# Routing tail of an attention + mixture-of-experts kernel: one-hots in two halves, a scan for the experts' ends, token words ahead of the tables

## The chip, the cores and the metric

One core of a Trainium2 chip. The metric is the device time of one execution in microseconds (us). The kernel before was run three times; the profile is of one further execution.

## The reference

Two layers are added to `x` (4 x 512 tokens, 512 wide). The first is an adjacency from a context (similarities, a top-30% threshold per row, a sigmoid) applied to the layer norm of `x`. The second, around whose start the change lies, routes each token to two of eight experts whose weights are rounded to -1, 0, 1 and whose activations are rounded to 8 bits:

```python
logits = x @ router_w.T
probs = jax.nn.softmax(logits, axis=-1)
top_w, top_i = jax.lax.top_k(probs, TOP_K)            # TOP_K = 2, E = 8
top_w = top_w / jnp.sum(top_w, axis=-1, keepdims=True)
combine = jnp.sum(top_w[..., None] * jax.nn.one_hot(top_i, E, dtype=x.dtype), axis=1)
for e in range(E):
    y_e = expert_ffn(x, gate_w[e], up_w[e], down_w[e])   # bitlinear: quantised x @ quantised w.T
    out = out + combine[:, e:e + 1] * y_e
```

## The kernel before

The first layer runs on the 16 tiles of 128 tokens (TT = 16), while the 24 expert matrices are loaded, scaled, rounded and clipped beside it. The routed part then works on 39 tiles (TILES) of 128 (token, expert) rows, sorted by expert, each expert's rows padded to whole tiles.

Between the two lies the routing tail, a serial stretch that begins when the chosen experts are known (`s_choice`):

- PE counts, with triangular and all-one matrices, how many earlier rows chose each expert (`rank_bank`, `s_rank`).
- DVE turns the counts into the number of tiles of each expert, sums these over the experts in three doubling steps (L1205 to L1213, each a copy and an add on at most 8 numbers) and gets for each of the 32 (token tile, choice) columns (PAIRED = 32) a slot: a tile number and a place in it (L1229 to L1234).
- DVE makes one-hots of them: `tile_hot` (39 x 32), `token_hot` (2 x 39 x 32) and `place_hot` (128 x 32 numbers in each partition, L1236 to L1239), and then raises `s_hot`.
- PE multiplies `place_hot` and `token_hot` column by column, 32 matmuls accumulating into one bank (L633), and raises `s_places`. The result says which token stands at which place of which tile.
- DVE makes `tile_tokens` of it (L1266 to L1269, the "token words": the indices of the gathers) and raises `s_tokens` (L1270).
- `rows_made(b)` (L1197, on DVE) clips the quantised token rows of batch b; ScalarE made them just before. SP stores each batch to `token_rows` in HBM (L410). POOL gathers rows by `tile_tokens` (L493), and its gathers wait for `s_tokens` and for all four stores.
- The tables (L1247 to L1261, on DVE): expert of each tile (`tab`, `tab_i`) and one packed word for each pair of tiles (`pair_words`). They end in `s_tables`. PE waits for `s_tables` and then loads 18 words of `pair_words` into its sequencer's registers (L692), since its 18 unrolled loop bodies take weight addresses from them. Behind that, in PE's order: `rows_T(0)`, `rows_T(1)` (transposes of gathered rows, L651), one word of `tab_i` (L645), `gate_up(0)` (L667), `rows_T(2)`, `gate_up(1)`, `act_T(0)` (L677), and then the loop over tiles 2 to 37.

After the token words DVE does the last weight work (two roundings L945, three clips L951, constants by tile L1326 to L1328) and then begins its part of the tiles: `rows_in` (L1278, L1281), `product` (L1286, expert tile times squared relu) and `quantise` (L1293 to L1303). ScalarE copies the transposes (L850) and makes relu and square (L826, L830); it has the rounding of matrix 21 (L738) ahead of the first copy. `gate_up(1)` waits for `product(0, 0)`, and so on: two products per tile.

DVE's order before and around the change is that of the program; every engine runs in its own order, and waits are on semaphores. `chain` marks DVE instructions and waits for them before a reader.

Of the kernel before, what the change touches and what calls it, by code (L numbers as in the profile page):

```python
# [19 lines left out]
P = 128  # L20
# [33 lines left out]
def build(nc, x, ctxT, wqT, wkT, gamma, routerT, gateT, upT, downT, out):  # L54
    B, N, H = x.shape
    D = wqT.shape[0]
    E = routerT.shape[-1]
# [15 lines left out]
    TILES = T * TOPK // P + E - 1  # L73

    ROW = H // 2 + 5
    SCALE, CHOSEN, WEIGHTS = H // 2, H // 2 + 1, H // 2 + 3
    PAIRED = TT * TOPK
    MATS = 3
    FIRST_KEPT = 2
# [19 lines left out]
    with ctx:  # L99
# [3 lines left out]
        def sem(name):  # L103
            return ctx.enter_context(nc.semaphore(name))

        bank = [ctx.enter_context(nc.psum_tensor(f"bank{i}", [P, 512], F32)) for i in range(8)]
# [10 lines left out]
        ones_f = sb("ones_f", [P, P])  # L117
# [20 lines left out]
        tile_tokens = sb("tile_tokens", [P, TILES], I32)  # L138
        one_based = sb("one_based", [P, 1])
        spare_row = sb("spare_row", [P, 1])  # L140
        first_token = sb("first_token", [P, PAIRED], BF16)
        tile_wide = sb("tile_wide", [P, TILES, PAIRED], BF16)
        place_wide = sb("place_wide", [P, P, PAIRED], BF16)
# [5 lines left out]
        ends = sb("ends", [P, 3, E])  # L149
# [137 lines left out]
        s_rows_stored = sem("token_rows_stored")  # L287
        s_hot = sem("one_hots_made")
        s_places = sem("tokens_placed")
        s_abs = sem("abs_sums")  # L290
# [161 lines left out]
        def _(pool):  # L452
# [51 lines left out]

            SOONER = 6
            for i in range(SOONER):
                gather(i)
            for b in range(B):
                pool.wait_ge(s_x1_stored[b], 16)
            for i in range(TILES):  # L510
# [6 lines left out]
        def _(pe):  # L517
# [112 lines left out]
            last.then_inc(s_rank, 1)  # L630
            pe.wait_ge(s_hot, 1)
            for n in range(PAIRED):
                last = nc.tensor.matmul(bank[2][:, 0:2 * TILES], place_hot[:, :, n],  # L633
                                        token_hot[:, :, :, n].rearrange("p w i -> p (w i)"),
                                        start=(n == 0), stop=(n == PAIRED - 1))
# [237 lines left out]
        def _(dve):  # L873
# [319 lines left out]
            def rows_made(b):  # L1193

                dve.wait_ge(s_quant, RT * b + RT)
                tiles = slice(RT * b, RT * b + RT)
                V.tensor_scalar(xq[:, tiles, 0:H], xq_i[:, tiles, 0:H], 127.0, -128.0,  # L1197
                                ALU.min, ALU.max).then_inc(s_rows_made, 1)

            dve.wait_ge(s_rank, 1)  # L1200
            rows, tiles, end = bank[1][:, TT * E:TT * E + E], ends[:, 0, :], ends[:, 2, :]
            chain(V.tensor_scalar(ends_i[:, 1, :], rows, 1.0, float(P - 1), ALU.max, ALU.add))
            chain(V.tensor_scalar(ends_i[:, 0, :], ends_i[:, 1, :], 7, None, ALU.arith_shift_right))
            chain(V.tensor_copy(tiles, ends_i[:, 0, :]))
            chain.note(V.tensor_copy(ends[:, 1, :], tiles))  # L1205
            chain.note(V.tensor_copy(ends[:, 2, :], tiles))
            chain.settle()
            src, dst = 1, 2
            for step in (1, 2, 4):
                chain.note(V.tensor_copy(ends[:, dst, 0:step], ends[:, src, 0:step]))  # L1210
                chain(V.tensor_tensor(ends[:, dst, step:E], ends[:, src, step:E], ends[:, src, 0:E - step], ALU.add))
                src, dst = dst, src
            end = ends[:, src, :]  # L1213
            chain(V.tensor_tensor(first_row[:, :], end, tiles, ALU.subtract))
# [9 lines left out]
            chain.settle()  # L1224
            rows_made(0)
            rows_made(1)
            slot, place_i, tile_i = (slots[:, n, :] for n in range(3))
# [6 lines left out]
            chain(V.tensor_copy(tile_of[:, :], tile_i))  # L1234
            each = lambda v, n: v.unsqueeze(1).to_broadcast([P, n, PAIRED])
            chain(V.tensor_tensor(tile_hot[:, :, :], tile_wide[:, :, :], each(tile_of[:, :], TILES), ALU.is_equal))  # L1236
            chain.note(V.tensor_scalar(token_hot[:, 0, :, :], tile_hot[:, :, :], one_based[:, :], None, ALU.mult))
            chain.note(V.tensor_tensor(token_hot[:, 1, :, :], tile_hot[:, :, :], each(first_token[:, :], TILES), ALU.mult))
            chain.note(V.tensor_tensor(place_hot[:, :, :], place_wide[:, :, :], each(place_in[:, :], P), ALU.is_equal))  # L1239
            chain.settle()  # L1240
            V.engine_nop().then_inc(s_hot, 1)
            rows_made(2)
            rows_made(3)
            for b in range(B):
# [17 lines left out]


            dve.wait_ge(s_places, 1)
            low_part, token_1 = token_parts[:, 0, :], token_parts[:, 1, :]
            chain(V.tensor_copy(low_part, bank[2][:, 0:TILES]))  # L1266
            chain(V.tensor_tensor(token_1, bank[2][:, TILES:2 * TILES], low_part, ALU.add))
            chain(V.tensor_scalar(low_part, token_1, 0.0, spare_row[:, :], ALU.is_equal, ALU.mult))
            chain(V.scalar_tensor_tensor(tile_tokens[:, :], token_1, -1.0, low_part, ALU.add, ALU.add))  # L1269
            V.engine_nop().then_inc(s_tokens, 1)  # L1270

# [122 lines left out]
```

## Time and profile before

| | |
|---|---|
| median of three runs | 526.06 us (521.16 to 527.73) |
| profiled execution | 524.02 us, its span 522.3 us |
| PE busy | 346.1 us (66%) |
| DVE busy | 441.4 us (85%) |
| ScalarE busy | 355.1 us (68%) |
| POOL busy | 133.9 us (26%) |
| granted TensorE clock, mean | 0.826 |

The span is from the first to the last instruction on the core. The routing tail runs from about 242 us to about 268 us of it, the routed tiles from there to the end.

### The profile page before, as it was taken

How to read it: one execution, taken by the hardware profiler on the slowest of the kernel's cores; microseconds unless marked ns; L12 is line 12 of the kernel's file. 1: busy time of each engine (PE TensorE's matmuls, PEld its weight loads, DVE VectorE, ACT ScalarE, POOL GpSimd, SP SyncE). 2: the span in 40 equal slices, each digit the busy share in tenths (PEclk: the TensorE clock that was granted, in tenths of full speed). 3: DMA queues.
4: the chain of work that ended last, by engine and by line, in shares of the span. 5: the costliest groups of instructions: out<-in, count | busy, mean ns of one | idle time of the engine just before them, and what ended most of it. 6: DMA issues, size and time to landing. Idle time of an engine off the chain costs nothing.

```text
span 522.3 us, 7802 instructions
## 1 busy us (share of the span) xinstructions
PE 346.1 (66%) x1940; PEld 193.5 (37%) x1940; DVE 441.4 (85%) x1045; ACT 355.1 (68%) x424; POOL 133.9 (26%) x118
## 2 busy tenths in 40 slices
PE   5920000000288696961358999999999999999970
PEld 2410000000155464751324555444544555555430
DVE  5889997989799999988898888888878888888850
ACT  3689295655785958758646777767767777777740
POOL 6000100000010000000061434445444554554231
PEclk9975555555598888985559999999999999999995
DMA  6999999999949978350419966757765545444323
GB/s 188 379 429 345 380 376 402 408 408 407 398 168 424 418 285 334 105 219 1 164 45 387 337 151 175 163 116 205 212 169 121 85 69 83 70 65 76 44 41 40
DMA packets 24661, 116.10 MB, mean 222 GB/s; under 512 B 2929, under 2 KB 5233, under 8 KB 17713
## 3 DMA queue, kind: packets, MB, share of 16 engines
q1 hardware_dynamic: 12288, 76.74, 38.9%
q0 software_dynamic: 10224, 34.71, 26.9%
q10 hardware_dynamic: 2112, 4.19, 2.2%
q8 instruction: 20, 0.33, 0.3%
q14 instruction: 17, 0.13, 0.1%
HBM read 79.81 MB, written 35.83 MB: 221 GB/s over the span
## 4 chain that ended last, share of the span: by engine, by line
PE 35%; DVE 23%; issue 14%; DMA 13%; ACT 8%; POOL 4%; DVEq 0%; POOLq 0%; SPq 0%; ACTq 0%
PE bank L667 16%; PE bank L687 8%; DMA rounded_weights<-w_out 6%; DVE arena L1018 5%; ACT w_junk L731 3%; DMA arena<-x_in 3%; PE bank L565 3%; DVE w_out L945 3%; POOL arena L493 3%; DVE w_out L951 2%; DMA out<-arena,tile_tokens 2%; PE bank L677 2%; POOL out L501 1%; PE bank L588 1%; PE bank L596 1%
## 5 line engine op out<-in xcount | busy, mean ns | idle before, releaser
L667 PE MATMUL bank<-arena_w,arena 128*128 x624 | 142.9, 383 | 1.5 <-issue 1.3
L501 POOL DMA_INDIRECT out<-arena,tile_tokens x39 | 69.2, 1774 | 119.2 <-DMA out<-arena,tile_tokens 105.9
L731 ACT ACTIVATE w_junk<-arena_w 128x4096 int8<-128x4096 f32 x24 | 86.7, 3612 | 6.5 <-DMA arena_w<-upT_in 5.8
L667 PEld LDWEIGHTS bank<-arena_w,arena 128*128 128x128 bf16 x624 | 60.1, 99 | 68.2 <-issue 5.4
L532 PE MATMUL bank<-abs_part,ones_f 128*128 128x1 f32 (+2 forms) x36 | 9.4, 330 | 102.5 <-DVE wscale L939 58.0
L687 PE MATMUL bank<-arena_w,arena 128*128 x312 | 73.7, 379 | 1.4 <-ACT arena L836 1.3
L826 ACT ACTIVATE arena<-bank 128x512 f32<-128x512 f32 x78 | 46.7, 598 | 39.2 <-PE bank L667 39.2
L1286 DVE TENSOR_TENSOR arena<-bank,arena 128x512 f32<-128x512 f32 x78 | 53.6, 688 | 23.1 <-ACT arena L830 22.9
L493 POOL DMA_INDIRECT arena<-token_rows,tile_tokens x39 | 45.3, 1161 | 83.2 <-DMA token_rows<-arena 63.6
L484 POOL DMA_DIRECT2D rounded_weights<-w_out x18 | 10.3, 576 | 177.6 <-DVE w_out L951 177.4
L1293 DVE TENSOR_REDUCE arena<-arena 128x1 f32<-128x1024 f32 x39 | 47.6, 1220 | 4.0
L830 ACT ACTIVATE arena<-arena 128x512 f32<-128x512 f32 x78 | 49.2, 631 | 2.5
L738 ACT ACTIVATE w_out<-arena_w,wscale 128x4096 int16<-128x4096 f32 x7 | 26.0, 3709 | 34.2 <-DVE wscale L939 34.2
L532 PEld LDWEIGHTS bank<-abs_part,ones_f 128*128 128x128 f32 x36 | 8.2, 284 | 104.8 <-issue 64.9
L1018 DVE TENSOR_SCALAR_CACHE_REDUCE arena<-arena_w,now 128x512 f32<-128x512 f32 x64 | 44.2, 743 | 0.1
L844 ACT ACTIVATE arena<-bank,arena 128x512 f32<-128x512 f32 x39 | 26.8, 687 | 22.7 <-DMA out<-arena,tile_tokens 17.6
L836 ACT COPY arena<-bank 128x1024 bf16<-128x1024 bf16 x39 | 38.8, 995 | 2.1 <-PE bank L677 2.1
L687 PEld LDWEIGHTS bank<-arena_w,arena 128*128 128x128 bf16 x312 | 29.1, 98 | 29.5 <-issue 2.2
L1297 DVE TENSOR_SCALAR arena<-arena 128x1024 f32<-128x1024 f32 x39 | 30.5, 781 | 1.4
L945 DVE TENSOR_SCALAR w_out<-arena_w,wscale 128x4096 int16<-128x4096 f32 x11 | 25.9, 2352 | 5.2 <-DMA rounded_weights<-w_out 4.7
L1300 DVE TENSOR_SCALAR arena<-arena 128x1024 bf16<-128x1024 f32 x39 | 27.1, 696 | 2.2
L565 PE MATMUL bank<-arena 128*128 128x512 f32 x32 | 24.1, 864 | 7.1 <-ACT arena L770 7.1
(218 smaller groups left out, 584.7 us busy)
## 6 DMA issues: line engine op xcount, KB each, us to landing
rounded_weights<-w_out POOLq DMA_DIRECT2D x18, 1024.0 KB, 10.5
arena_w<-gateT_in SPq DMA_DIRECT2D x8, 2048.0 KB, 12.0
arena_w<-upT_in SPq DMA_DIRECT2D x8, 2048.0 KB, 9.9
arena_w<-downT_in SPq DMA_DIRECT2D x8, 2048.0 KB, 12.3
arena_w<-rounded_weights SPq DMA_DIRECT2D x12, 1024.0 KB, 7.5
arena_w<-rounded_weights SPq DMA_DIRECT2D x12, 512.0 KB
arena<-x_in SPq DMA_DIRECT2D x4, 1024.0 KB, 7.4
out<-arena ACTq DMA_DIRECT2D x4, 1024.0 KB, 8.5
```

What stands on the lines that cost most here:

```text
L493: pool.indirect_dma_start(xr_f[i % ROWS_AHEAD], None, rows_dram[:, :], bass.IndirectOffsetOnAxis(ap=tile_tokens[:, i:i + 1], axis=0)).then ...
L501: pool.indirect_dma_start(sums[:, :], bass.IndirectOffsetOnAxis(ap=tile_tokens[:, i:i + 1], axis=0), y_sb[i % 2], None, compute_op=ALU.add ...
L565: last = nc.tensor.matmul(bank[2 + t][:, :], diag[b % 2][:, t, :], x_all[:, b * RT + t, :], start=True, stop=False)
L667: last = nc.tensor.matmul(bank[2 * hf + m][:, :], xT[par][:, k, :], slot_w[:, bass.ds(at + (m * WLEN + k * I + hf * 512), 512)], start=(k ...
L687: last = nc.tensor.matmul(bank[6 + par][:, :], aT[par][:, k, :], slot_w[:, bass.ds(at + (2 * WLEN + k * H), H)], start=(k == 0), stop=(k = ...
L731: nc.scalar.activation(w_junk[:, :], stage[stage_of[n]], ACT.Abs, accum_out=abs_part[:, n:n + 1]).then_inc(s_abs, 1)
L826: nc.scalar.activation(relu_sb[hf], bank[2 * hf][:, :], ACT.Relu).then_inc(s_act_order, 1)
L830: nc.scalar.activation(sq_sb[hf], relu_sb[hf], ACT.Square).then_inc(s_sq, 1)
L945: V.tensor_scalar(rounded_int(n), stage[stage_of[n]], wscale[:, n:n + 1], 1.0, ALU.mult, ALU.min).then_inc(s_w8[stage_of[n]], 1)
L1018: chain.note(V.tensor_scalar(junk[i % RT], sim[:, i, :], now[:, 0, i:i + 1], None, ALU.is_gt, ALU.add, accum_out=now[:, 1, i:i + 1]))
L1286: V.tensor_tensor(act_sb[:, hf * 512:(hf + 1) * 512], bank[2 * hf + 1][:, :], sq_sb[hf], ALU.mult).then_inc(s_act, 1)
L1293: chain(V.tensor_reduce(top, act_sb, AX.X, ALU.max, apply_absolute_value=True))
```

## The change

Five edits, all in the routing tail:

- The one-hots are made in two halves of 16 columns (HALF), with the clips `rows_made(1)` to `rows_made(3)` between the halves; `rows_made(0)` goes ahead of the wait for the ranks. PE's 32 matmuls wait for the first half, and from the 17th on for the second.
- The sum over the experts is one `tensor_tensor_scan`.
- The token words are made directly behind the one-hots, and the tables behind them.
- The waits for the stores of x1 stand ahead of POOL's first gathers, no longer behind the first six.
- Within a half `place_hot` is made before the two parts of `token_hot`, whose own increment replaces a separate no-operation.

```diff
             SOONER = 6
+            for b in range(B):
+                pool.wait_ge(s_x1_stored[b], 16)
             for i in range(SOONER):
                 gather(i)
-            for b in range(B):
-                pool.wait_ge(s_x1_stored[b], 16)
...
-            pe.wait_ge(s_hot, 1)
             for n in range(PAIRED):
+                if n % HALF == 0:
+                    pe.wait_ge(s_hot, n // HALF + 1)
...
+            rows_made(0)
             dve.wait_ge(s_rank, 1)
...
-            chain.note(V.tensor_copy(ends[:, 1, :], tiles))
-            chain.note(V.tensor_copy(ends[:, 2, :], tiles))
-            chain.settle()
-            src, dst = 1, 2
-            for step in (1, 2, 4):
-                chain.note(V.tensor_copy(ends[:, dst, 0:step], ends[:, src, 0:step]))
-                chain(V.tensor_tensor(ends[:, dst, step:E], ends[:, src, step:E], ends[:, src, 0:E - step], ALU.add))
-                src, dst = dst, src
-            end = ends[:, src, :]
+            chain(V.tensor_tensor_scan(end, ones_f[:, 0:E], tiles, 0.0, ALU.mult, ALU.add))
...
-            rows_made(0)
-            rows_made(1)
...
-            each = lambda v, n: v.unsqueeze(1).to_broadcast([P, n, PAIRED])
-            chain(V.tensor_tensor(tile_hot[:, :, :], tile_wide[:, :, :], each(tile_of[:, :], TILES), ALU.is_equal))
-            chain.note(V.tensor_scalar(token_hot[:, 0, :, :], tile_hot[:, :, :], one_based[:, :], None, ALU.mult))
-            chain.note(V.tensor_tensor(token_hot[:, 1, :, :], tile_hot[:, :, :], each(first_token[:, :], TILES), ALU.mult))
-            chain.note(V.tensor_tensor(place_hot[:, :, :], place_wide[:, :, :], each(place_in[:, :], P), ALU.is_equal))
-            chain.settle()
-            V.engine_nop().then_inc(s_hot, 1)
-            rows_made(2)
-            rows_made(3)
+            each = lambda v, n: v.unsqueeze(1).to_broadcast([P, n, HALF])
+            halves = [slice(u * HALF, u * HALF + HALF) for u in range(2)]
+            for u, h in enumerate(halves):
+                if u:
+                    for b in range(1, B):
+                        rows_made(b)
+                chain.note(V.tensor_tensor(tile_hot[:, :, h], tile_wide[:, :, h], each(tile_of[:, h], TILES), ALU.is_equal))
+                V.tensor_tensor(place_hot[:, :, h], place_wide[:, :, h], each(place_in[:, h], P),
+                                ALU.is_equal).then_inc(s_hot_order, 1)
+                chain.settle()
+                V.tensor_scalar(token_hot[:, 0, :, h], tile_hot[:, :, h], one_based[:, :], None,
+                                ALU.mult).then_inc(s_hot_order, 1)
+                V.tensor_tensor(token_hot[:, 1, :, h], tile_hot[:, :, h], each(first_token[:, h], TILES),
+                                ALU.mult).then_inc(s_hot, 1)
+            dve.wait_ge(s_places, 1)
+            low_part, token_1 = token_parts[:, 0, :], token_parts[:, 1, :]
...
+            V.scalar_tensor_tensor(tile_tokens[:, :], token_1, -1.0, low_part, ALU.add, ALU.add).then_inc(s_tokens, 1)
+
             for b in range(B):
                 dve.wait_ge(s_x1_stored[b], 16)
...
             V.engine_nop().then_inc(s_tables, 1)
-
-            dve.wait_ge(s_places, 1)
...
-            V.engine_nop().then_inc(s_tokens, 1)
```

How the instructions stand, first on DVE around the one-hots. `w_out` is the buffer that holds slots and one-hots, `arena` the token rows. Before:

```order
L1233 CAST w_out<-w_out 128x32
L1234 CAST w_out<-w_out 128x32
L1236 TENSOR_TENSOR w_out<-tile_wide,w_out 128x1248
L1237 TENSOR_SCALAR w_out<-w_out,one_based 128x1248
L1238 TENSOR_TENSOR w_out<-w_out,first_token 128x1248
L1239 TENSOR_TENSOR w_out<-place_wide,w_out 128x4096
L1241 ISA
L1197 TENSOR_SCALAR arena<-arena 128x4x512 x2
L1247 CAST ends_i<-ends 128x8
```

The same place in the change:

```order
L1227 CAST w_out<-w_out 128x32
L1228 CAST w_out<-w_out 128x32
L1235 TENSOR_TENSOR w_out<-tile_wide,w_out 128x39x16
L1236 TENSOR_TENSOR w_out<-place_wide,w_out 128x128x16
L1239 TENSOR_SCALAR w_out<-w_out,one_based 128x39x16
L1241 TENSOR_TENSOR w_out<-w_out,first_token 128x39x16
L1200 TENSOR_SCALAR arena<-arena 128x4x512 x3
L1235 TENSOR_TENSOR w_out<-tile_wide,w_out 128x39x16
L1236 TENSOR_TENSOR w_out<-place_wide,w_out 128x128x16
L1239 TENSOR_SCALAR w_out<-w_out,one_based 128x39x16
L1241 TENSOR_TENSOR w_out<-w_out,first_token 128x39x16
```

Four instructions became eight of half the size, in runs of 16 numbers, and three clips moved between the halves.

Second, on DVE, the end of the tables and the token words (the COPY from `bank` is the first that needs PE's result). Before:

```order
L1260 ISA pair_words<-pair_words 128x36
L1258 TENSOR_SCALAR pair_words<-slot_of 128x18
L1260 ISA pair_words<-pair_words 128x36
L1261 ISA
L1266 COPY w_out<-bank 128x39
L1267 TENSOR_TENSOR w_out<-bank,w_out 128x39
L1268 TENSOR_SCALAR w_out<-w_out,spare_row 128x39
L1269 SCALAR_TENSOR_TENSOR tile_tokens<-w_out 128x39
L1270 ISA
```

In the change, from the end of the second half of the one-hots:

```order
L1241 TENSOR_TENSOR w_out<-w_out,first_token 128x39x16
L1245 COPY w_out<-bank 128x39
L1246 TENSOR_TENSOR w_out<-bank,w_out 128x39
L1247 TENSOR_SCALAR w_out<-w_out,spare_row 128x39
L1248 SCALAR_TENSOR_TENSOR tile_tokens<-w_out 128x39
L1253 CAST ends_i<-ends 128x8
L1254 TENSOR_TENSOR arena<-iota_t,ends 128x39x7
L1256 TENSOR_REDUCE tab<-arena 128x39
L1257 CAST tab_i<-tab 128x39
```

The twelve table instructions stood ahead of the wait for PE and now stand behind it and behind the four of the token words.

Third, on PE, from the matmuls on the one-hots to the first transposes, with the waits. Before:

```order
L633 MATMUL bank<-w_out 128x78 [waits one_hots_made]
L633 MATMUL bank<-w_out 128x78 x31
L532 MATMUL bank<-abs_part,ones_f 128x3 [waits weight_scales,abs_sums]
L692 TENSOR_LOAD pair_words [waits tile_tables]
L692 ISA x36
L651 MATMUL bank<-ident_b,arena 128x128 [waits routed_transpose_copied,routed_rows_in0]
```

The same in the change:

```order
L636 MATMUL bank<-w_out 128x78 [waits one_hots_made]
L636 MATMUL bank<-w_out 128x78 x15
L636 MATMUL bank<-w_out 128x78 [waits one_hots_made]
L636 MATMUL bank<-w_out 128x78 x15
L535 MATMUL bank<-abs_part,ones_f 128x3 [waits weight_scales,abs_sums]
L695 TENSOR_LOAD pair_words [waits tile_tables]
L695 ISA x36
L654 MATMUL bank<-ident_b,arena 128x128 [waits routed_transpose_copied,routed_rows_in0]
```

The 32 matmuls have a second wait in the middle; what stands behind the wait for the tables is unchanged.

## Rows read from the trace of the kernel before

**Rows 1.** Busy time of each engine in a stretch, whole core: PE, PEld, DVE, ACT, POOL, clock, DMA.

```profile
290.00:340.00 50.00, 49.97 (x312) 25.71 (x311) 42.17 (x102) 38.36 (x60) 20.80 (x15) 1.00 0.74 196
```

**Rows 2.** The chain that ended last: start us, us, what.

```profile
255.43 5.03 DMA token_rows<-arena
...
261.31 2.57 POOL arena L493
...
284.57 0.62 PE bank L677 x8
```

**Rows 3.** Line 493, its instruction at 261.3 us: issue to landing of the first gather.

```profile
DMA to landing us min/median/max: 4.4/4.4/4.4
```

**Rows 4.** PE's sequencer, lines 692 and 645: ns min/median/max, first and last start us.

```profile
L692 PEldq FUSED_REGOPS  x18: 146/146/165, 260.2 to 265.0; - x18
L692 PEldq SEQ_ASSERT  x18: 18/18/28, 260.4 to 265.3; - x18
L692 PEldq TENSOR_LOAD <-pair_words x1: 1795/1795/1795, 258.3 to 258.3; - x1
...
L645 PEldq TENSOR_LOAD <-tab_i x2: 313/317/321, 267.2 to 270.5; - x2
```

**Rows 5.** Timeline, PE: start us, us, line and operation, count, idle before and releaser.

```profile
254.18 4.88 PE L633 MATMUL bank<-w_out 128*128 128x78 bf16 x32 [10.01 <-DVEq L1241]
...
265.73 0.61 PE L651 MATMUL bank<-ident_b,arena 128*128 128x128 bf16 x4 [6.37 <-DMA arena<-token_rows,tile_tokens]
267.22 0.61 PE L651 MATMUL bank<-ident_b,arena 128*128 128x128 bf16 x4 [0.88 <-DMA arena<-token_rows,tile_tokens]
268.30 5.47 PE L667 MATMUL bank<-arena_w,arena 128*128 x16 [0.48 <-issue]
...
274.25 3.62 PE L667 MATMUL bank<-arena_w,arena 128*128 x16 [0.26 <-issue]
```

**Rows 6.** Timeline, DVE, from the ranks to the token words.

```profile
244.20 0.17 DVE L1202 TENSOR_SCALAR ends_i<-bank 128x8 int32<-128x8 f32 x1 [0.80 <-PE bank L628]
...
244.81 0.17 DVE L1205 COPY ends<-ends 128x8 f32<-128x8 f32 x1
...
245.89 0.17 DVE L1214 TENSOR_TENSOR first_row<-ends 128x8 f32<-128x8 f32 x1
...
247.66 1.29 DVE L1197 TENSOR_SCALAR arena<-arena 128x2048 bf16<-128x2048 int16 x2
...
249.76 0.81 DVE L1236 TENSOR_TENSOR w_out<-tile_wide,w_out 128x1248 bf16<-128x1248 bf16 x1
250.60 0.55 DVE L1237 TENSOR_SCALAR w_out<-w_out,one_based 128x1248 bf16<-128x1248 bf16 x1
...
251.78 2.28 DVE L1239 TENSOR_TENSOR w_out<-place_wide,w_out 128x4096 bf16<-128x4096 bf16 x1
...
255.31 0.17 DVE L1247 CAST ends_i<-ends 128x8 int32<-128x8 f32 x1
...
259.09 0.20 DVE L1266 COPY w_out<-bank 128x39 f32<-128x39 f32 x1 [0.87 <-PE bank L633]
...
259.83 0.20 DVE L1269 SCALAR_TENSOR_TENSOR tile_tokens<-w_out 128x39 int32<-128x39 f32 x1
```

**Rows 7.** Timeline, ScalarE, around the first copy of a transpose.

```profile
260.62 3.71 ACT L738 ACTIVATE arena_w<-arena_w,wscale 128x4096 int16<-128x4096 f32 x1 [4.80 <-DVE wscale L939]
266.37 0.59 ACT L850 COPY arena<-bank 128x512 bf16<-128x512 bf16 x1 [2.05 <-PE bank L651]
```

**Rows 8.** Timeline, DVE, at the first routed tile.

```profile
272.82 0.22 DVE L1278 SCALAR_TENSOR_TENSOR arena<-arena,tab 128x2 f32<-128x2 f32 x1 [0.24 <-DVE arena_w L951]
...
275.10 0.69 DVE L1286 TENSOR_TENSOR arena<-bank,arena 128x512 f32<-128x512 f32 x1 [0.92 <-ACT arena L830]
```

**Rows 9.** Stretches of PE alone: busy us (instructions), granted clock, DMA share, GB/s.

```profile
271.00:272.00 1.00, 1.00 (x4) 0.50 0.52 134
272.00:273.00 1.00, 1.00 (x6) 0.97 0.06 16
```

More of the change, by code:

```diff
@@ L77, in build @@
     PAIRED = TT * TOPK
+    HALF = PAIRED // 2
     MATS = 3
@@ L288, in build @@
         s_hot = sem("one_hots_made")
+        s_hot_order = sem("one_hots_order")
         s_places = sem("tokens_placed")
@@ L1234, in _ @@
             chain(V.tensor_copy(tile_of[:, :], tile_i))
-            each = lambda v, n: v.unsqueeze(1).to_broadcast([P, n, PAIRED])
-            chain(V.tensor_tensor(tile_hot[:, :, :], tile_wide[:, :, :], each(tile_of[:, :], TILES), ALU.is_equal))
-            chain.note(V.tensor_scalar(token_hot[:, 0, :, :], tile_hot[:, :, :], one_based[:, :], None, ALU.mult))
-            chain.note(V.tensor_tensor(token_hot[:, 1, :, :], tile_hot[:, :, :], each(first_token[:, :], TILES), ALU.mult))
-            chain.note(V.tensor_tensor(place_hot[:, :, :], place_wide[:, :, :], each(place_in[:, :], P), ALU.is_equal))
-            chain.settle()
-            V.engine_nop().then_inc(s_hot, 1)
-            rows_made(2)
-            rows_made(3)
+            each = lambda v, n: v.unsqueeze(1).to_broadcast([P, n, HALF])
[14 more added lines that the diff above has]
+            low_part, token_1 = token_parts[:, 0, :], token_parts[:, 1, :]
+            chain(V.tensor_copy(low_part, bank[2][:, 0:TILES]))
+            chain(V.tensor_tensor(token_1, bank[2][:, TILES:2 * TILES], low_part, ALU.add))
+            chain(V.tensor_scalar(low_part, token_1, 0.0, spare_row[:, :], ALU.is_equal, ALU.mult))
+            V.scalar_tensor_tensor(tile_tokens[:, :], token_1, -1.0, low_part, ALU.add, ALU.add).then_inc(s_tokens, 1)
             for b in range(B):
@@ L1261, in _ @@
             V.engine_nop().then_inc(s_tables, 1)
-            dve.wait_ge(s_places, 1)
[L1265 to L1269, printed above, removed]
-            V.engine_nop().then_inc(s_tokens, 1)
             def rows_in(i, par, at):
```

## The prediction, made before the changed kernel was run

> **What bounds the kernel now.** I read the stretches first. From 290 us on PE is busy nearly all the time at the full clock [rows 1], so the routed tiles are bound by PE, and the change, which touches nothing in them, can only move the time at which they start. Next the chain that ended last: it enters PE's steady run at 284.57 us and before that follows DVE through the first two tiles, back over the first gate/up products to a gather of POOL and the stores of the token rows [rows 2]. Read alone, this says: store and gather earlier, and win. But a chain shows one releaser at each step, so I looked for what else was due at the same moment.
>
> Two things are. PE's first transpose starts at 265.73, released by the gather [rows 5], which was issued at 261.31 and landed 4.4 later [rows 2, 3]. PE's sequencer, however, had itself only just come free: when the tables were ready, at 258.3, it began to load 18 words (1.80 us) and unpacked them, one every 0.28 us, until 265.3 [rows 4]. That is 7.0 us of work that cannot start before the tables end, and it had only 0.4 us of slack. The other one is DVE: it finishes its weight work at 272.6 and starts on tile 0 at once; in the first tile it idles only 0.92 us, before the second product at 275.10 [rows 8].
>
> So the start of the tiles has three feeders: the gather, the tables (through PE's registers) and DVE's weight work. The change makes the first earlier and moves the second behind it.
>
> **The change part by part.** Times are of the profiled execution.
>
> *Ahead of the ranks.* `rows_made(0)` costs about 0.65 (1.29 for two) and now lies in the 0.80 in which DVE waits for PE's ranks [rows 6]: hidden. If ScalarE's rows were late it would show, but two such clips ran without an idle gap at 247.66. So nothing.
>
> *The scan.* What it replaces runs from 244.81 to 245.89, 1.08. No row shows a scan. An instruction on 8 numbers takes 0.17 and the next dependent one follows after 0.20 (244.20 to 244.81 is three) [rows 6]. I take 0.21, since its 8 numbers put it nearest to these; the ends are 0.17 and 1.08 (no gain). Saved: 0.87.
>
> *The clips out of the way.* Two are gone from ahead of the slots: 1.29 less the 0.08 by which one instruction overlaps the next, 1.21. The one-hots so begin at 249.76 - 0.87 - 1.21 = 247.68.
>
> *The halves.* Whole, the two on tiles take 0.81 each, the multiplication by a scalar 0.55 and the one on places 2.28 [rows 6]. From 1248 numbers in 0.81 and 4096 in 2.28, a number costs 0.00052 and an instruction 0.15. Half of each is then 0.48, 0.38, 0.48 and 1.22; with 0.08 of overlap at each and no wait left that isn't covered, a half takes 2.24 until the next instruction and 2.32 until it is done. The first is done at 250.0. Three clips follow (1.83), so the second begins at 251.75 and is done at 254.07. Before, all of it was done at 251.78 + 2.28 = 254.06. The three clips (1.83) and some 0.26 of fixed costs eat the 2.08 that was saved: **the last one-hot is no earlier**. The stretch without a row is that each run is now 16 numbers instead of one long one. Bounds: 2.24 as worked out, or one number a cycle, which for the three two-input instructions adds 0.33 + 1.07 + 0.33 = 1.7 per half. I take the first; the row of the whole is of the same operation and type.
>
> The Trainium skill ("VectorE: DVE Perf Modes", section "What auto-detection actually checks") makes two numbers a cycle depend on 16-bit types and a step of 1, not on the length of a run. By it the halves keep the rate of the rows and the sum stands; were the rate lost, the sum would be 3.4 higher. No row of before has such short runs.
>
> *PE's matmuls.* 32 take from 254.18 to DVE's release at 259.09, 4.91 [rows 5, 6]. The first 16 now run beside the clips, from 250.0; the other 16 need 2.46, to 256.6. DVE has nothing left to do from 254.1 to 256.6: the clips and the tables that filled this time stand elsewhere now.
>
> *Token words, then tables.* The words take 259.09 to 260.03, 0.94; they are now ready at 257.5 instead of 260.03. The tables took from 255.31 to 258.3 (the release of PE's load [rows 4]), 2.97; they now run from 257.5 to 260.5. So `s_tables` comes **2.2 later**.
>
> *Stores and gathers.* The last clip is done at 251.8 instead of 255.4, so the last store lands (5.03 [rows 2]) at 256.9; three stores now follow each other closely, and I allow 1.5 more for that. With the words at 257.5, POOL's first gather starts by 259.3 and lands by 263.7. The waits for x1's stores were over long before. This edit costs nothing; x1 was stored before the ranks began, and if it were not, the gathers would be late by that much.
>
> *PE's registers.* Behind the wait for the tables on PE stand the load, the unpacking and then everything of the routed tiles. 260.5 + 7.0 = 267.5. The gathers have landed by then: the registers are what PE waits for. The first transpose is at 267.6 instead of 265.73. ScalarE copies it 0.64 after its start and for 0.59 [rows 7]; its rounding (3.71) now starts near 261.0 and is over by 264.8, clear of it. So the second transpose starts at 268.9, and `gate_up(0)` 1.08 behind it as before (267.22 to 268.30 [rows 5]): at 269.95 instead of 268.30, **1.65 later**. Bounds: if the long load at 258.3 was long only because PE was still at work, and would take the 0.32 of the one-word load [rows 4], the shift falls to 0.2. I take 1.8, since 18 words at 0.09 on top of 0.2 fit both rows.
>
> *DVE.* Its weight work starts 0.5 later (tables end at 260.5 against words at 260.03) and ends 0.5 later, at 273.1. Both products of tile 0 wait for PE and ScalarE, which are 1.65 later, so this is covered; the products move by 1.65, and everything to 284.57 with them.
>
> *Clock.* `gate_up(0)` took 5.47 because the clock was 0.50 (1.2 GHz) until 272 us, after a long stretch with little of PE's work, and full (2.4 GHz) from there [rows 9]. I keep 5.47. All 16 at the full clock take 3.62, as `gate_up(1)` [rows 5]; all at half of it some 7.2, twice as much. So -1.9 to +1.7 hangs on when the clock rises.
>
> **Sum.** +1.65, that is 524.02 + 1.7 = 525.7 for an execution like the profiled one. The median of the three runs is 2.0 above the profiled execution, and from it the sum is 527.8. I take the middle, 526.8.
>
> **The rivals.**
> *The gather was the gate (faster).* If PE's registers don't hold the transposes up, the tiles could start some 2 us sooner. Then DVE decides: it is 0.5 later, and only the 0.92 of idle time before 275.10 can go, so the gain is 0.92 - 0.5 = 0.4: 523.6, or 525.6 from the median. For it: the profile names the gather as the releaser. Against: the unpacking rows end 0.4 before it. It decides if the first transpose starts before 265.3.
> *Short runs are slow (slower still).* Each half costs 1.7 more and both lie ahead of the tables: 1.65 + 3.4 = 5.1, 529.1, or 531.1. Against: the type and the operation are unchanged. It decides from the first microsecond of the halves.
> *It comes out even.* The registers gate, but the clock rises early in `gate_up(0)` or the load is short: 0.2 to -0.4, about 524. For it: 1.65 is no larger than what the clock can give.
>
> **How the numbers follow.** Forecast, tiles start 1 to 3 later: 0.70. Gather the gate: 0.12. Short runs slow: 0.07. Even: 0.11. The likeliest gives 526.8. The three runs lie 6.6 us apart, more than any of these cases: low 522.5 (the faster rival on a low run), high 530.5 (the forecast with a cold clock on a high run, without all of the slow halves). A measurement of this kernel can tell about 2%, 10.5 us, from no change. No case reaches that, so within 2% gets 0.97, slower 0.02, faster 0.01.
>
> **What would show it.** Right, if after the change: the last one-hot is done near 254.1; DVE idles about 2.5 us between it and the token words; the token words are ready 2 to 2.5 us sooner, and the gathers with them; PE's 18-word load starts 2.2 later, and the first transpose follows its last unpacking, with the gather long landed; DVE now idles before tile 0's first product. Wrong, if the load or the unpacking is much shorter, if the halves take over 2.6 each, or if the first transpose is earlier than 265.7.

## The result

The changed kernel took 530.25 us (median of six, 527.43 to 532.57) beside 526.89 us of the kernel before (six, 521.16 to 535.33): a ratio of 1.0093, 95% interval 1.0048 to 1.0138. It is slower, by less than the 2% that counts as a change here. Two later comparisons of the same two kernels gave 1.0039 (0.9997 to 1.0081) and 1.0003 (0.9965 to 1.0042); the mean of the three is 1.0045, 2.4 us. Medians here are of all executions, while ratios and their intervals leave out, as slow ones, those more than 1.5% above the fastest of their kernel.

The profiled execution took 530.77 us, its span 529.0 against 522.3. That is 6.7 more, far above 2.4, so the first thing to do is to cut the span where the change lies. I take as marks the first DVE instruction that reads the ranks (before: L1202, after: L1206), and PE's eight transposes of tile 1's activations, with which its steady run begins [rows 2].

DVE after, from the ranks to tile 0's products (start us, us, instruction, idle before and releaser; [rows 6, 8] before):

```profile
242.78 0.17 DVE L1206 TENSOR_SCALAR ends_i<-bank 128x8 int32<-128x8 f32 x1 [0.20 <-PE bank L630]
...
246.27 0.48 DVE L1235 TENSOR_TENSOR w_out<-tile_wide,w_out 128x624 bf16<-128x624 bf16 x1
246.67 1.22 DVE L1236 TENSOR_TENSOR w_out<-place_wide,w_out 128x2048 bf16<-128x2048 bf16 x1
...
248.48 1.89 DVE L1200 TENSOR_SCALAR arena<-arena 128x2048 bf16<-128x2048 int16 x3
...
252.11 0.47 DVE L1241 TENSOR_TENSOR w_out<-w_out,first_token 128x624 bf16<-128x624 bf16 x1
255.23 0.20 DVE L1245 COPY w_out<-bank 128x39 f32<-128x39 f32 x1 [2.65 <-PE bank L636]
...
255.98 0.20 DVE L1248 SCALAR_TENSOR_TENSOR tile_tokens<-w_out 128x39 int32<-128x39 f32 x1
...
259.67 2.50 DVE L948 TENSOR_SCALAR arena_w<-arena_w,wscale 128x4096 int16<-128x4096 f32 x1
...
273.69 0.69 DVE L1284 TENSOR_TENSOR arena<-bank,arena 128x512 f32<-128x512 f32 x1 [1.36 <-ACT arena L833]
...
276.26 0.69 DVE L1284 TENSOR_TENSOR arena<-bank,arena 128x512 f32<-128x512 f32 x1 [1.62 <-ACT arena L833]
```

PE's sequencer after, line 695 (line 692 before [rows 4]):

```profile
L695 PEldq FUSED_REGOPS  x18: 146/146/165, 261.0 to 265.9; - x18
L695 PEldq SEQ_ASSERT  x18: 18/18/28, 261.3 to 266.1; - x18
L695 PEldq TENSOR_LOAD <-pair_words x1: 1795/1795/1795, 259.2 to 259.2; - x1
```

PE after, timeline [rows 5 before]:

```profile
248.62 2.52 PE L636 MATMUL bank<-w_out 128*128 128x78 bf16 x16 [5.88 <-DVE w_out L1241]
252.64 2.56 PE L636 MATMUL bank<-w_out 128*128 128x78 bf16 x16 [1.50 <-DVE w_out L1241]
...
266.32 0.58 PE L654 MATMUL bank<-ident_b,arena 128*128 128x128 bf16 x4 [10.82 <-issue]
267.67 0.59 PE L654 MATMUL bank<-ident_b,arena 128*128 128x128 bf16 x4 [0.77 <-ACT arena L853]
...
285.74 0.62 PE L680 MATMUL bank<-ident_b,arena 128*128 128x128 bf16 x8 [0.49 <-DVE arena L1298]
```

POOL after, its first and third gather:

```profile
257.74 1.03 POOL L495 DMA_INDIRECT arena<-token_rows,tile_tokens  x1 [60.45 <-DMA token_rows<-arena]
...
260.36 2.62 POOL L495 DMA_INDIRECT arena<-token_rows,tile_tokens  x1 [0.30 <-issue]
```

Counted from the ranks (244.20 before, 242.78 after):

| event | before | after | difference | by the steps of the prediction |
|---|---|---|---|---|
| last one-hot done | 9.86 | 9.80 | -0.1 | 0.0 |
| token words ready | 15.83 | 13.40 | -2.4 | -2.5 |
| first gather starts | 17.11 | 14.96 | -2.2 | -2.0 |
| tables ready, list begins | 14.1 | 16.4 | +2.3 | +2.2 |
| last word unpacked | 21.1 | 23.3 | +2.2 | +2.2 |
| first transpose | 21.53 | 23.54 | +2.0 | +1.9 |
| second product of tile 0 | 30.90 | 33.48 | +2.6 | +1.65 |
| PE's steady run begins | 40.37 | 42.96 | +2.6 | +1.65 |

The reader should see three things. DVE idles 2.65 us for PE where the tables had stood. The words and gathers are over 2 us sooner, and no one takes them up: PE's transpose is no longer released by a gather, its wait ends with "issue", which is its own sequencer, 0.2 behind the last assertion of the list. And everything behind it is late by 2.6.

The rest of the 6.7 lies elsewhere. The ranks came 1.4 us sooner, in a part that the change doesn't touch. And from 284.57 or 285.74 to ScalarE's last scaling, before and after lasted 223.7 and 231.1 us, 7.4 more. What follows that scaling took 1.8 us less than before (12.2 for 14.0). Start, ranks, loop and tail together, 2.6 - 1.4 + 7.4 - 1.8, make up the difference of the spans. Stretches of both kernels in this loop (columns as in [rows 1]), before and then after:

```profile
385.00:395.00 10.00, 9.81 (x64) 5.10 (x63) 7.66 (x20) 8.42 (x14) 5.49 (x4) 1.00 0.75 172
```

```profile
385.00:395.00 10.00, 6.22 (x30) 2.90 (x31) 6.22 (x17) 7.18 (x12) 5.77 (x4) 0.83 0.42 62
```

What stands there in the changed kernel, from the timelines of POOL, SP's queue and ScalarE:

```profile
374.89 1.82 POOL L503 DMA_INDIRECT out<-arena,tile_tokens  x1 [3.96 <-DMA out<-arena,tile_tokens]
...
385.88 1.59 POOL L503 DMA_INDIRECT out<-arena,tile_tokens  x1 [7.87 <-DMA out<-arena,tile_tokens]
```

```profile
375.66 0.80 SPq L424 DMA_DIRECT2D arena_w<-rounded_weights  x2
```

```profile
385.77 0.69 ACT L847 ACTIVATE arena<-bank,arena 128x512 f32<-128x512 f32 x1 [6.62 <-DMA out<-arena,tile_tokens]
```

An add to the output, issued at 374.89, landed only near 385.6, while the last expert's gate and up weights were loaded. ScalarE waited 6.62 us for its buffer, PE ran dry, and part of the stretch ran at the lower clock (0.83 in its mean). Whether the change has a part in this was the open question for the runs.

### The profile page after: what moved, and what is told of

Read it like the earlier page. It is cut to its first block, busy times and chain, and to the rows that moved or that the text cites. A ratio compares the mean times of both kernels' runs of the same rounds, so it can differ in the third digit from the quotient of the medians.

```text
span 529.0 us, 7770 instructions
## 1 busy us (share of the span) xinstructions
PE 347.2 (66%) x1914; PEld 194.5 (37%) x1940; DVE 440.2 (83%) x1042; ACT 355.3 (67%) x424; POOL 131.6 (25%) x118
## 3 DMA queue, kind: packets, MB, share of 16 engines
q0 software_dynamic: 10224, 34.71, 26.3%
## 4 chain that ended last, share of the span: by engine, by line
PE 37%; DVE 25%; DMA 14%; issue 13%; ACT 5%; POOL 3%; POOLq 0%; SPq 0%; DVEq 0%; ACTq 0%
PE bank L670 18%; PE bank L690 9%; DVE arena L1021 7%; DMA rounded_weights<-w_out 6%; DVE w_out L948 4%; DMA arena<-x_in 3%; DVE w_out L954 3%; PE bank L680 2%; PE bank L567 2%; DMA out<-arena,tile_tokens 2%; ACT w_junk L734 2%; POOL arena L495 1%; PE bank L654 1%; DMA token_rows<-arena 1%; PE bank L598 1%
## 5 line engine op out<-in xcount | busy, mean ns | idle before, releaser
L495 POOL DMA_INDIRECT arena<-token_rows,tile_tokens x39 | 42.6, 1091 | 87.0 <-DMA token_rows<-arena 60.5
L486 POOL DMA_DIRECT2D rounded_weights<-w_out x18 | 10.3, 577 | 177.1 <-DVE w_out L954 176.9
L680 PE MATMUL bank<-ident_b,arena 128*128 128x128 bf16 x312 | 23.9, 219 | 5.3 <-DVE arena L1298 5.3
```

The source lines that it names most:

```text
L495: pool.indirect_dma_start(xr_f[i % ROWS_AHEAD], None, rows_dram[:, :], bass.IndirectOffsetOnAxis(ap=tile_tokens[:, i:i + 1], axis=0)).then ...
```

## The experiments

All were compared with the kernel before on the same chip, in three sets whose medians for it were 527.57, 526.71 and 527.71 us. No ratio below reaches 2% either way; "faster" and "slower" mean that the interval leaves out 1. "Start" below is the time from the ranks to PE's steady run in the profiled execution; "loop" is from there to ScalarE's last scaling.

**One part undone: the tables first again.**

```diff
-            dve.wait_ge(s_places, 1)
-            low_part, token_1 = token_parts[:, 0, :], token_parts[:, 1, :]
...
             for b in range(B):
                 dve.wait_ge(s_x1_stored[b], 16)
...
             V.engine_nop().then_inc(s_tables, 1)
+            dve.wait_ge(s_places, 1)
+            low_part, token_1 = token_parts[:, 0, :], token_parts[:, 1, :]
...
```

> The change with one part undone: the tables stand ahead of the wait for PE's placing matmuls again, the token words behind them. Theory (PE's register list, which waits for the tables, is the gate): measured from the ranks, the tables end 3.5 us sooner than in the change and 1.3 sooner than in the kernel before, the first transpose comes 1.5 sooner than before, and the whole is about 1.3 us faster than the kernel before and 3.6 faster than the change. Rival (the gather is the gate): the token words are 0.5 us later than in the change, so the whole is no faster than the change.

Measured: 525.03 us, ratio 0.994 (0.9899 to 0.998): faster than the kernel before. The part was the costly one: its start takes 37.9 us, 5.1 less than the change's and 2.5 less than before. The rows of such a start are shown further down, of a kernel whose start is 37.9 too.

**That part alone, in the kernel before.**

> The kernel before with one part of the change alone: the tables behind the token words. Theory (register list): the tables end at about 263.0 instead of 258.3 us, the list of 18 words at 270.0, the first transpose 4.3 us later, the whole 4 to 5 us slower. Rival (gather): token words and gathers stay where they are, only DVE's weight work is 2.9 later, of which 0.9 is covered: 2.0 us slower, with the first transpose unmoved.

Its edit is the move of the change's last hunk and nothing else (with the waits for x1's stores kept ahead of the words). Measured: 530.63 us, ratio 1.0052 (1.0016 to 1.0088). Of its DVE, PE's sequencer and PE:

```profile
247.49 0.17 DVE L1202 TENSOR_SCALAR ends_i<-bank 128x8 int32<-128x8 f32 x1 [0.80 <-PE bank L628]
```

```profile
L692 PEldq TENSOR_LOAD <-pair_words x1: 1802/1802/1802, 266.6 to 266.6; - x1
```

```profile
273.77 0.58 PE L651 MATMUL bank<-ident_b,arena 128*128 128x128 bf16 x4 [11.12 <-issue]
...
291.98 0.62 PE L677 MATMUL bank<-ident_b,arena 128*128 128x128 bf16 x8 [0.50 <-DVE arena L1301]
```

The list begins 19.1 behind the ranks (5.0 later than before), the first transpose comes at 26.3 (4.8 later), the start takes 44.5 (4.1 more). The gather rival wanted an unmoved first transpose and is out. The size at the start is the expected 4 to 5; the whole moved by 2.7 (0.8 to 4.6), less than was expected.

**The disputed cost doubled: the list loaded twice, in the kernel before.**

```diff
+            nc.values_load_multi_w_load_instructions(
+                pair_words[0:1, 0, 0:PAIRS], engines=[mybir.EngineType.PE], min_val=0,
+                max_val=EXPERTS_IN * SLOT_B - 1, bass_reorder=False)
             words = nc.values_load_multi_w_load_instructions(
```

> The kernel before with PE's list of 18 words loaded twice. Theory (the list ends 0.4 us ahead of the gather, and all of it is on the path from there): the second list adds 7.0 us, the first transpose comes 6.6 us later and the whole is 6 to 7 us slower, of which nothing is absorbed later. Rival (the gather is the gate and the list lies beside it with room): 0 to 2 us slower.

Measured: 532.48 us, ratio 1.0126 (1.0066 to 1.0186), 6.6 us. DVE, PE's sequencer, POOL and PE:

```profile
241.03 0.17 DVE L1205 TENSOR_SCALAR ends_i<-bank 128x8 int32<-128x8 f32 x1 [0.79 <-PE bank L628]
```

```profile
L692 PEldq TENSOR_LOAD <-pair_words x1: 1802/1802/1802, 255.2 to 255.2; - x1
L695 PEldq TENSOR_LOAD <-pair_words x1: 1616/1616/1616, 262.2 to 262.2; - x1
```

```profile
258.14 2.59 POOL L493 DMA_INDIRECT arena<-token_rows,tile_tokens  x1 [62.20 <-DMA token_rows<-arena]
```

```profile
269.07 0.58 PE L651 MATMUL bank<-ident_b,arena 128*128 128x128 bf16 x4 [12.88 <-issue]
...
287.87 0.62 PE L677 MATMUL bank<-ident_b,arena 128*128 128x128 bf16 x8 [0.49 <-DVE arena L1303]
```

One list lasts 7.0 us (255.2 to 262.2). The gather stayed 17.1 behind the ranks; the first transpose went from 21.5 to 28.0 and the start from 40.4 to 46.8, by 6.5 both. The list was within half a microsecond of the gate in the kernel before, and nothing up to PE's steady run absorbs what is added to it.

**The list taken away from the start: one word at each pass, in the changed kernel.**

```diff
-            words = nc.values_load_multi_w_load_instructions(
-                pair_words[0:1, 0, 0:PAIRS], engines=[mybir.EngineType.PE], min_val=0,
-                max_val=EXPERTS_IN * SLOT_B - 1, bass_reorder=False)[1]
...
             for j in range(PAIRS):
+                word = pe.value_load(pair_words[0:1, 0, j:j + 1], min_val=0, max_val=EXPERTS_IN * SLOT_B - 1)
```

> The changed kernel, but PE loads one packed word at the head of each pass of its 18 loop bodies instead of all 18 ahead of the first transpose. Theory (the list is what the transposes wait for): the first transpose comes about 17.9 us behind the ranks instead of 23.5, then DVE's weight work, over 29.2 us behind the ranks, is the gate, the second product of tile 0 comes at 30.6 instead of 33.5, and the whole is 2.9 us faster than the change, if the 18 short loads in the loop hide behind PE's queue (if they don't, each costs up to 0.5, 9 us in all). Rival (the gather or the rounding on ScalarE is the gate): the first transpose moves by less than 1 us.

Measured: 531.72 us, ratio 1.0109 (1.0054 to 1.0165). Slower, though its start does what the theory says. DVE, PE's sequencer, PE, and what PE waited for between 290 and 500 us (us in total, times, longest):

```profile
246.64 0.17 DVE L1204 TENSOR_SCALAR ends_i<-bank 128x8 int32<-128x8 f32 x1 [0.20 <-PE bank L630]
...
276.85 0.68 DVE L1282 TENSOR_TENSOR arena<-bank,arena 128x512 f32<-128x512 f32 x1
```

```profile
L702 PEldq TENSOR_LOAD <-pair_words x18: 302/474/1103, 281.2 to 489.1; - x18
```

```profile
265.04 0.58 PE L654 MATMUL bank<-ident_b,arena 128*128 128x128 bf16 x4 [5.70 <-issue]
...
286.32 0.62 PE L680 MATMUL bank<-ident_b,arena 128*128 128x128 bf16 x8
```

```profile
PE bank L670 <- issue: 3.3, 14, 0.3
PE bank L654 <- issue: 0.9, 3, 0.5
```

The first transpose is at 18.4 instead of 23.5, the second product at 30.2 instead of 33.5, with no idle time on DVE before it: DVE's weight work is the next gate, as expected. The first transpose now follows its gather, which was issued at 262.11 and landed 2.8 later. The start is 39.7, shorter by 3.3 than the change's. But the 18 small loads do not hide: they show as issue time in front of PE's work, 4.2 us in these two rows where the first profile of the change has 0.2, and the loop took 230.9. The forecast of 2.9 us less than the change missed for this reason. So the list is better ahead of the loop; what costs is to make it wait.

**The weights of experts 4 to 7 not loaded, in both kernels.**

```diff
-                    sp.dma_start(slot_of_matrix(e, m), w_dram[n, :, :]).then_inc(s_gate_up_in, 16)
+                    sp.dma_start(slot_of_matrix(e, m)[:, 0:cols], w_dram[n, :, 0:cols]).then_inc(s_gate_up_in, 16)
```

with `cols` 64 for these experts, and likewise for the down weights. The work stays the same, but the output of experts 4 to 7 is then that of other weights.

> The kernel before, with the weights of experts 4 to 7 not loaded (64 columns of each piece instead of all, the rest of the slot keeps the weights of another expert), so that 12 MB of loads no longer meet POOL's adds in the loop over the tiles. Theory (long landings of adds under these loads stall PE): the adds land in about 4 us throughout, PE doesn't stall between 300 and 500 us, the whole is 1 to 5 us faster than the kernel before and scatters less. Rival (the loads are not what makes the loop vary): the same time and scatter as before.

> The changed kernel, with the weights of experts 4 to 7 not loaded, as in the run beside it. Theory (the change costs 2.3 to 2.6 us at the start of the tiles, and the rest of the measured difference is stalls under the loads): 2.5 us above the run beside it. Rival (the change makes the loop itself slower, whatever the loads do): about 5 us above it.

Measured: 522.3 us (520.43 to 524.76), ratio 0.9925 (0.9893 to 0.9957), and with the change 525.91 us (523.33 to 529.05), ratio 1.0001 (0.9965 to 1.0036). By the ratios the kernel before gains 3.9 us by this, the change 2.3 against the mean of its three comparisons. The start is 40.5 and 43.2: 2.6 apart, as in the kernels themselves. The loop is 221.6 and 220.7, the two shortest of all runs, and PE's longest wait between 290 and 500 us is 0.2 in both. The two medians differ by 3.6. The means of the 11 and 12 executions differ by 3.4, with a 95% interval of some 1.9 to 4.9: room for the 2.6 of the start, hardly for the rival's 5. The adds behind 285 us, from issue to landing, first in the kernel before with all loads and then without those of experts 4 to 7:

```profile
DMA to landing us min/median/max: 4.5/5.1/10.0
```

```profile
DMA to landing us min/median/max: 4.5/5.0/6.2
```

The median is nearly the same, the tail is gone, and the 11 executions lie within 4.3 us where the 34 with the loads lie within 13.9. So without the loads the change makes the loop no longer, and with them it is longer and scatters more. That the late adds are the way in which the loads do it fits these rows, but the loads were taken away whole and not the late adds alone.

**Four buffers for the scaled rows, instead of two.**

```diff
-        y_sb = [carve(H) for _ in range(2)]
+        y_sb = [carve(H) for _ in range(YS)]
...
-                if not (isinstance(i, int) and i < 2):
-                    act.wait_ge(s_added, 16 * i - 16)
+                if i >= YS:
+                    act.wait_ge(s_added, 16 * (i - YS + 1))
```

> The kernel before with four buffers instead of two for the scaled rows that POOL adds to the output, so that ScalarE's scaling waits for the add of four tiles ago. Theory (what makes the loop over the tiles last 224 to 231 us instead of 221 is a late add that holds a buffer, and so PE, under the weight loads): ScalarE no longer waits for adds between 290 and 500 us, PE has no gap there, the whole is 2 to 4 us faster than the kernel before and scatters less. Rival (the adds are late on average, or the loads themselves hold PE up): no difference.

> The changed kernel with four such buffers. Theory (the change costs 2.6 us at the start of the tiles and nothing further down): 2.6 us above the run beside it, and 42.9 us from the ranks to the second transposes of an activated tile, as in both profiles of the change. Rival (the change costs more in the loop through the adds): 4 to 5 us above with two buffers, and less with four.

> The change with the tables first and four such buffers, as a version that may beat both kernels. Theory: both gains add, 2.5 us at the start of the tiles and 2 to 4 in the loop: about 522 us, 4.5 to 6.5 below the kernel before. Rival (the two gains are the same time): no faster than the version with the tables first alone, 3 us below.

Measured: before 527.11 us, 0.997 (0.9927 to 1.0012); change 529.47 us, 1.0061 (1.0032 to 1.0091); change with the tables first 525.19 us, 0.9957 (0.9917 to 0.9997). By the medians the change is 2.4 us above the run beside it, by the ratios 4.8, and their intervals leave room for the 2.6; the starts are 40.3 and 43.0. But the buffers buy nothing that these runs can tell: the forecasts of 2 to 4 us for them, and of 522 us for the last version, were missed. ScalarE no longer waits for adds at all; PE waits instead for gathered rows, which POOL issues in turn with the adds. In the change with four buffers an add issued at 374.02 took 10.3 us to land, and PE's transpose at 385.08 then waited 2.1 us for rows whose gather had been issued behind it, at 375.92. With the change, between 290 and 500 us:

```profile
PE bank L655 <- DMA arena<-token_rows,tile_tokens: 3.2, 2, 2.1
```

The loops were 223.0, 226.7 and 226.6. My theory of the loop was half right: a late add stalls PE, but not through the buffer alone.

The start of the version with the tables first, on DVE, PE's sequencer, POOL and PE:

```profile
245.59 0.17 DVE L1207 TENSOR_SCALAR ends_i<-bank 128x8 int32<-128x8 f32 x1 [0.20 <-PE bank L631]
```

```profile
L696 PEldq TENSOR_LOAD <-pair_words x1: 1792/1792/1792, 258.3 to 258.3; - x1
```

```profile
259.87 2.98 POOL L496 DMA_INDIRECT arena<-token_rows,tile_tokens  x1 [61.23 <-DVE tile_tokens L1269]
```

```profile
265.44 0.59 PE L655 MATMUL bank<-ident_b,arena 128*128 128x128 bf16 x4 [7.13 <-DMA arena<-token_rows,tile_tokens]
...
267.92 4.76 PE L671 MATMUL bank<-arena_w,arena 128*128 x16 [0.55 <-issue]
```

The list begins at 12.7 behind the ranks, 1.4 sooner than before, and ends near 19.7; the gather lands at 19.8 and releases the transpose at 19.85, 1.7 sooner than before. All three feeders (gather, list, DVE) have moved forward together, and the start takes 37.9, 2.5 less than before. I had expected 1.3 to 1.5; the other microsecond is in `gate_up(0)`, 4.76 us instead of 5.47.

**The one-hots whole, with the tables first.**

> The changed kernel with the tables first, as in the run before, and with the one-hots made whole again, all three remaining clips behind them (the scan and the early first clip stay). Theory (the halves only trade: their gain at PE is paid by the clips between them and fixed costs on DVE): the last one-hot is done 2.0 us sooner behind the ranks than with the halves, PE's 32 matmuls end within 0.4 us of where they did, tables 0.2 sooner, the last clip 2.0 later, and with it the last store and the first gather up to 1 us later: the whole within 1 us of the version with halves. Rival (the halves are where the gain of that version comes from): 2 us slower than it.

The edit puts back the four whole one-hot instructions and the single wait of PE, with the three clips behind them. Measured: 526.34 us, ratio 0.9983 (0.9947 to 1.0019), against 0.994 (0.9899 to 0.998) with the halves. By the ratios that is 2.3 us slower, but the intervals overlap, so the totals don't settle it. Of its profiled execution, the ranks, the first gather and PE's steady run:

```profile
246.45 0.17 DVE L1205 TENSOR_SCALAR ends_i<-bank 128x8 int32<-128x8 f32 x1 [0.20 <-PE bank L630]
```

```profile
264.29 1.10 POOL L495 DMA_INDIRECT arena<-token_rows,tile_tokens  x1 [65.51 <-DMA token_rows<-arena]
```

```profile
286.60 0.62 PE L679 MATMUL bank<-ident_b,arena 128*128 128x128 bf16 x8 [0.49 <-DVE arena L1293]
```

The gather starts 17.8 behind the ranks instead of 14.3, released by the stores. I had said at most 1 us later; it is 3.5 in this execution. The start takes 40.2, which is 2.3 more than with the halves and within 0.2 of the kernel before. I had expected the whole within 1 us of the version with halves; the rival, that the gain of that version comes from the halves, said 2 us slower, and the start agrees with the rival. It is one execution, in which the load of the list also took 2.61 us for the usual 1.80, but the gather, which released the first transpose, came after the list. What the halves buy, as far as this shows, is not PE's early start but the early clips, and so the early stores.

**The change again, twice.**

> The changed kernel once more, for more executions beside those of the kernel before. Theory (2.6 us at the start of the tiles, the rest chance): the ratio comes down towards 1.005 (2.6 of 527), and the first 43 us behind the ranks look as in the first profile, while the stretch from there to the end differs from it by microseconds. Rival (the change costs more, further down): the ratio stays at 1.009 and the long stall of PE behind an add is there again at the same tile.

> The changed kernel a third time, beside the others. Theory: 1.005 of the kernel before (2.6 us), as the first 43 us behind the ranks say. Rival: 1.009, as first measured.

Measured: 529.36 us, 1.0039 (0.9997 to 1.0081), and 527.96 us, 1.0003 (0.9965 to 1.0042). The starts were 42.9 and 43.0; the loops 222.2 and 227.3. In the first of these the loop was shorter than in the profiled execution of the kernel before. Yet an add issued at 373.41, less than 1 us ahead of the same weight loads, was as late there as in the first profile:

```profile
DMA to landing us min/median/max: 10.9/10.9/10.9
```

ScalarE waited 2.1 us for its buffer, and PE not at all. So one late add alone does not stretch the loop.

| kernel | start | loop | ratio |
|---|---|---|---|
| before | 40.4 | 223.7 | 1 |
| before, four buffers | 40.3 | 223.0 | 0.997 |
| before, small loads | 40.5 | 221.6 | 0.9925 |
| change, three profiles | 43.0, 42.9, 43.0 | 231.1, 222.2, 227.3 | 1.0093, 1.0039, 1.0003 |
| change, four buffers | 43.0 | 226.7 | 1.0061 |
| change, small loads | 43.2 | 220.7 | 1.0001 |
| change, list in the loop | 39.7 | 230.9 | 1.0109 |
| change, tables first, four buffers | 37.9 | 226.6 | 0.9957 |
| change, tables first | 37.9 | 229.4 | 0.994 |
| change, tables first, one-hots whole | 40.2 | 229.7 | 0.9983 |
| before, tables last | 44.5 | 226.4 | 1.0052 |
| before, list twice | 46.8 | 226.0 | 1.0126 |

The start repeats to 0.3 us wherever kernels with the same start were profiled more than once; the loop varies by 9 us with the change alone. The ranks themselves came between 241.0 and 250.0 us in these profiles. The loops of 229.4 and 229.7 are of executions of 531.36 and 530.81 us; the start of 37.9 is the same in that of 531.36 and in that with four buffers, of 525.35.

## Why the prediction was wrong, and where it was right

The direction, the mechanism and the way to it held. The number did not: 526.8 was forecast, 0.7 above the median of the time, and 530.25 was measured, 3.4 above its own. That 530.25 lies inside the stated range of 522.5 to 530.5 proves little: its upper end was made of the forecast with a cold clock on a high run, and a high run is chance.

- **One-hots in halves.** Right. A half took 2.21 until the clips (246.27 to 248.48 in the profile after) for 2.24 forecast, and the last one-hot was where it had been. The Trainium skill ("VectorE: DVE Perf Modes", "What auto-detection actually checks") has the rate hang on type and step; the trace agrees: 2048 numbers in runs of 16 took 1.22, as forecast. The rival of slow short runs is out.
- **Scan.** Right: 0.18 for the instruction, 0.21 to the next.
- **Early clip.** Right: hidden, with 0.20 of idle time left.
- **Tables behind the words.** Right: 2.3 for 2.2. Undone, the whole gains; alone, it costs.
- **PE's list as the gate.** Right, and the rival of the gather is out: with the list twice the gather was unmoved and the transpose 6.5 later; with the list gone the transpose came 5.1 sooner. One term beside it was off and moved nothing: the first gather was to land 4.4 after its issue, and landed 2.9 after it in the second repeat.
- **From the first transpose to `gate_up(0)`.** 1.65 was forecast. In the second repeat of the change, where all 16 matmuls are recorded, it starts 26.0 behind the ranks against 24.1: 1.9. That is 0.3 missed, spread over the list, the copy and the second transpose.
- **`gate_up(0)` itself: the step that failed.** "I keep 5.47." It took longer. Of that repeat, the matmuls and two stretches of all engines (PE, PEld, DVE, ACT, POOL, clock, DMA):

```profile
269.89 6.17 PE L670 MATMUL bank<-arena_w,arena 128*128 x16 [0.52 <-issue]
```

```profile
274.00:275.00 1.00, 1.00 (x4) 0.32 (x3) 0.19 (x1) 0.75 (x2) 0.72 (x1) 0.50 0.76 131
275.00:276.00 1.00, 1.00 (x7) 0.53 (x6) 0.76 (x4) 0.00 (x0) 0.22 (x1) 0.96 0.89 377
```

  In the kernel before the clock rose from 1.2 to 2.4 GHz some 3.8 us after the start of these matmuls [rows 9], in the change 5.2 after. Counted from the ranks, the matmuls began 1.9 later and the clock rose 3.3 later (31.2 for 27.9). With 6.17 for 5.47 this is +0.7, inside the bounds that were given (-1.9 to +1.7) but taken as zero: to keep 5.47 was to let the rise of the clock move along with the matmuls, for which no row spoke. With it the sum is 1.65 + 0.3 + 0.7 = 2.6, which is what three profiles show. With the tables first the same matmuls took 4.76, 0.7 less than before.
- **The sum as a time.** Also failed: "I take the middle, 526.8". The profiled execution lay 2.0 below the median of the runs, and halving that gap took 1.0 us out of a forecast of 1.65, so that the number hardly said "slower". A shift belongs on the median that it is compared with.
- **The loop.** The prediction held it fixed behind 284.57. For the difference of the kernels this stands (with the small loads 221.6 and 220.7), for a single execution not: it varies by 9 us. The first comparison gave 3.4 by the medians and 4.9 by the ratio (2.5 to 7.3), the later two 2.1 (up to 4.3) and 0.2 (up to 2.2). The first two hold the 2.6 of the start, the third ends just short of it, and none asks for a cost in the loop beside it. Shown is that the loop shortens and steadies without the loads of experts 4 to 7; why one add lands in 5 us and another in 10.7 under them, and why a late one holds PE up in one execution and not in another, is open.

## What to carry to other kernels

The chain of waits names one releaser at each step; list everything that is due within a microsecond of it, sequencer work such as register loads included, before making the named one faster. Here the work that feeds a serial 7 us list was put behind work that feeds a gather with room to spare. And where a loop scatters by more than the change is worth, measure from a mark just ahead of the change to one just behind it: that told 2.6 us to 0.3 while whole executions needed dozens of runs.

## What was not expected of the hardware

PE's sequencer takes 1.80 us to load 18 words (0.30 for one) and 0.28 for each to unpack, 7.0 in all; single words in the loop took 0.30 to 1.10. The list repeats to 0.1 us but for two of the loads of 18 words, which took 1.62 (the second list of two) and 2.61. A load inside a loop of nearly full PE is not hidden: 17 waits of about 0.25 us each.

The first gather of POOL took 1.03 us where DVE ran only small instructions and 2.4 to 3.1 where it ran the long f32 scaling of line 945 (2.35). In the change the third gather, issued 0.7 us into that scaling, took 2.62. The Trainium skill ("SBUF — State Buffer", "SBUF: two separate sides") describes this: descriptors made on GpSimd wait while DVE holds the port pair that they share. These times agree with it.
